# ScalarE in place of VectorE copies the first pass's down-projection results out of psum

## The diff under test

For visits below 23 the copy of a D step's psum slot moves from VectorE's walk of the list to ScalarE's, at the same place of the list. It gets a semaphore of its own (`yp_ev`), and who waits for the copy (TensorE for the psum slot, the store of `yst`) waits for that one. The wait for the store that frees `yst` moves along. The second pass's adds stay on VectorE.

```diff
+                yp_ev = sem("w_ypev")
...
-                vacated = {"s": es_done, "o": p_done, "turn": bt, "X": x_cp, "U": h_ev, "D": y_ev, "pv": pv_ev}
+                vacated = {"s": es_done, "o": p_done, "turn": bt, "X": x_cp, "U": h_ev, "D": yp_ev, "pv": pv_ev}
...
-                            s.wait_ge(y_ev, 8 * vis + st[2] + 1)
+                            if vis < NT:
+                                s.wait_ge(yp_ev, 8 * vis + st[2] + 1)
+                            else:
+                                s.wait_ge(y_ev, 8 * (vis - NT) + st[2] + 1)
...
-                        if before.get(st):
-                            t.wait_ge(vacated[before[st][0]], nth[before[st]] + 1)
+                        prior = before.get(st)
+                        if prior and prior[0] == "D" and prior[1] >= NT:
+                            t.wait_ge(y_ev, nth[prior] + 1 - 8 * NT)
+                        elif prior:
+                            t.wait_ge(vacated[prior[0]], nth[prior] + 1)
...
+                        elif kind == "D" and st[1] < NT:
+                            vis, j = st[1:]
+                            n, tl = divmod(j, 2)
+                            if n == 0 and vis:
+                                s.wait_ge(y_st[tl], 16 * vis)
+                            s.wait_ge(dn_mm, nth[st] + 1)
+                            s.activation(yst[tl][:, n * 256:(n + 1) * 256], slot(place[st]), AF.Copy).then_inc(yp_ev, 1)
...
-                            if n == 0 and vis >= NT:
-                                v.wait_ge(yp_ld[tl], 16 * (vis - NT + 1))
-                            elif n == 0 and vis:
-                                v.wait_ge(y_st[tl], 16 * vis)
-                            v.wait_ge(dn_mm, nth[st] + 1)
-                            if vis < NT:
-                                v.tensor_copy(yst[tl][:, cols], slot(place[st])).then_inc(y_ev, 1)
-                            else:
+                            if vis >= NT:
+                                if n == 0:
+                                    v.wait_ge(yp_ld[tl], 16 * (vis - NT + 1))
+                                v.wait_ge(dn_mm, nth[st] + 1)
                                 v.tensor_add(yst[tl][:, cols], yst[tl][:, cols], slot(place[st])).then_inc(y_ev, 1)
```

## What the kernel has to compute

```python
# attention: 16 heads of 64, blocks of 64 keys, running maximum, o divided by l at every block
s = jnp.einsum('bhnqd,bhkd->bhnqk', qb, kj) * scale
m_new = jnp.maximum(m, s.max(axis=-1))
p = jnp.exp(s - m_new[..., None])
alpha = jnp.exp(m - m_new)
l_new = alpha * l + p.sum(axis=-1)
o_new = (alpha[..., None] * o + jnp.einsum('bhnqk,bhkd->bhnqd', p, vj)) / l_new[..., None]

# mixture: 8 experts, 1024 -> 4096 -> 1024, two of them for each token
h1 = jnp.einsum('bth,efh->btef', x, w1) + b1
h1 = jax.nn.gelu(h1, approximate=False)
expert_outputs = jnp.einsum('btef,ehf->bteh', h1, w2) + b2
mixed_output = jnp.sum(topk_expert_outputs * topk_weights[..., None], axis=2)

x = x + attention(xn) + mixture(xn)
```

## Baseline

| what | value |
|---|---|
| time, median of 3 runs | 4014.87 us (4010.76 to 4025.72) |
| the profiled execution: its own time | 4027.97 us |
| its span on the slowest core, core 3 | 4026.2 us |
| span of the other cores | 3968.4 to 4003.9 us |
| granted TensorE clock, mean of core 3 | 0.939 |
| first pass's copies of D, first to last start | 1546.5 to 2743.7 us |
| busy of 300 us in 2100 to 2400: PE, DVE, ACT | 249.66, 240.62, 214.65 us |
| idle in 1700 to 2600: `es` exp on ACT, for DVE's row maximum | 185.7 us, 133 times |
| idle in 1700 to 2600: U matmuls on PE, for the D copy on DVE | 13.9 us, 11 times |

### Profiler output for the unedited kernel

One profiled execution on the slowest core, in us unless ns is written; L12 is line 12 of the kernel. 1 busy time (PEld: TensorE's weight loads), 2 busy tenths in 40 slices (PEclk: granted clock), 3 DMA queues, 4 the chain that ended last, 5 costly groups with the idle time before them and its releaser, 6 DMA issues. The chain is left out here.

```text
span 4026.2 us, 65591 instructions; the slowest of 8 cores (3968.4 to 4026.2 us)
## 1 busy us (share of the span) xinstructions
PE 3267.5 (81%) x22884; PEld 2136.9 (53%) x22884; DVE 2243.9 (56%) x3299; ACT 1867.7 (46%) x2286; POOL 779.7 (19%) x797
## 2 busy tenths in 40 slices
PE   5788776877967978888878878888878888888986
PEld 3335554655533436665555555556555555566652
DVE  4442111111156536777888778878777778871116
ACT  2201111111112115556767767777767767775540
POOL 2001221222111002222122212211111111112212
PEclk9899888889998989999999999999999999999988
DMA  7162687665265553674434463144645544448329
GB/s 176 43 148 94 131 151 144 138 132 117 91 176 200 116 146 79 144 141 101 101 72 106 92 127 80 40 98 108 131 100 129 119 101 104 102 108 168 94 89 342
DMA packets 185132, 491.08 MB, mean 122 GB/s; under 512 B 79623, under 2 KB 92583, under 8 KB 160240
## 3 DMA queue, kind: packets, MB, share of 16 engines
q0 software_dynamic: 94208, 264.28, 36.1%
q1 hardware_dynamic: 90608, 222.62, 16.2%
HBM read 1249.74 MB, written 134.74 MB: 344 GB/s over the span
## 5 line engine op out<-in xcount | busy, mean ns | idle before, releaser
L1616 PE MATMUL psum<-l_xgt,wA 128*128 128x256 bf16 x5888 | 773.4, 279 | 149.6 <-ACT hraw L1663 61.8
L1616 PEld LDWEIGHTS psum<-l_xgt,wA 128*128 128x128 bf16 x5888 | 577.3, 100 | 382.5 <-issue 221.2
L1628 PE MATMUL psum<-wA,l_h 128*128 128x256 bf16 x5888 | 720.1, 277 | 72.6 <-ACT hraw L1663 54.7
L1642 ACT ACTIVATE es<-psum,rn 128x1024 f32<-128x1024 f32 x512 | 571.7, 1117 | 439.6 <-DVE rn L1711 424.0
L137 POOL DMA_INDIRECT wA<-l1w,wrow x368 | 374.3, 1017 | 1909.5 <-PE psum L1616 1275.3
L1708 DVE TENSOR_REDUCE mx<-psum 128x16 f32<-128x1024 f32 x512 | 625.3, 1221 | 156.4 <-PE psum L1568 138.8
L1628 PEld LDWEIGHTS psum<-wA,l_h 128*128 128x128 bf16 x5888 | 578.1, 99 | 236.6 <-issue 121.2
L1717 DVE TENSOR_REDUCE sg<-es 128x16 f32<-128x1024 f32 x512 | 624.3, 1219 | 30.9 <-ACT es L1642 28.9
L1656 ACT ACTIVATE pt<-psum 128x1024 bf16<-128x1024 f32 x512 | 523.4, 1022 | 103.4 <-PE psum L1584 101.0
L1663 ACT ACTIVATE hraw<-psum,l_b 128x256 f32<-128x256 f32 x736 | 336.6, 477 | 185.5 <-PE psum L1616 179.9
L1584 PE MATMUL psum<-qa,ka 128*128 128x512 bf16 x1024 | 313.2, 388 | 86.4 <-ACT es L1642 79.9
(11 more groups left out here) (262 smaller groups left out, 3034.0 us busy)
## 6 DMA issues: line engine op xcount, KB each, us to landing
s_y<-e_y SPq DMA_DIRECT2D x46, 512.0 KB
s_yp<-l_y SPq DMA_DIRECT2D x46, 512.0 KB
l_y<-s_yp SPq DMA_DIRECT2D x46, 512.0 KB
s_y<-l_y SPq DMA_DIRECT2D x46, 512.0 KB
wA<-shared POOLq DMA_DIRECT2D x12, 1024.0 KB
s_xgt<-l_xgt SPq DMA_DIRECT2D x23, 512.0 KB
l_xgt<-s_xgt SPq DMA_DIRECT2D x23, 512.0 KB
n_xr<-x SPq DMA_DIRECT2D x16, 512.0 KB, 5.0
```

The costliest lines, as they stand in the source:

```text
L1616: mm = t.matmul(slot(place[st]), wA[:, w0:w0 + 128], xgt[vis % 2][:, k * 256:(k + 1) * 256], start=(k == 0), stop=(k == KT - 1))
L1628: mm = t.matmul(slot(place[st]), h[vis % 2][:, fm * 256 + tl * 128:fm * 256 + (tl + 1) * 128], wA[:, w0:w0 + 256], start=(fm == 0), stop=( ...
L1642: s.activation(es[n % 2][:], unit(place[("s",) + st[1:]]), AF.Exp, bias=rn[:, n % 4:n % 4 + 1]).then_inc(es_done, 1)
```

## On the chip

The edit cost 1.9% of the run time.

The kernel takes 4093.75 us, median of four runs, against 4015.85 us before: the ratio is 1.0186, with a 95% interval of 1.016 to 1.0213. One of the four took 4318.31 us, the others 4088.16 to 4094.61 us.

What follows compares the result with a forecast made beforehand. No engine full; the bound is the round trip score matmuls, VectorE row maximum, ScalarE exp, psum unit free, plus the list's fixed order. 57 + 57 - 40, about 70 us slower, gave 4080 us, range 4005 to 4150 us.

Steps and rivals of the forecast that it cites:

- Step 1: Three D steps behind Gelu, first pass: ScalarE's copies wait for Gelu's end, about 2.5 us a visit, 57 us slower.
- Step 2: D steps ahead of an exp: the exp starts 1.8 us later, 1 us of it lasting, 57 us slower.
- Step 3: VectorE in the first pass: 184 copies, 77 us, leave it, counted as 40 us of relief.
- VectorE's relief winning: VectorE's in-order work is the real limit, ScalarE's row-maximum waits shrink: about 3985 us; chance 0.15 for faster.
- ScalarE simply had too much work: Explanation tested in the follow-ups, not in the prediction: the loss goes by ScalarE's added work; no chance given.

## Afterwards

### Why the prediction was right: in the sum, not in its terms

The prediction was 4080 us, within 4005 to 4150 us, and slower with a chance of 0.74. The measured time is 4093.75 us, against 4015.85 us before. The direction and the main cause were right. Of the three terms one had the right wait but left out the clock, one was a cost that didn't appear, and one was a gain larger than any measured. That the total came so near is luck.

**The main cause.** Behind each Gelu of the first pass stand three down-projection steps, there to keep TensorE busy while ScalarE is shut for 6.2 us (two table loads of 1.28 us and 3.62 us of Gelu). That works only if VectorE empties their psum. After the change ScalarE does, in order, so the first copy waits for the end of Gelu, and TensorE stands still because the third step, or a pv step (the matmuls with the values) ahead of it, needs that slot: 110.0 us of waits in 23 visits on core 3. Part of that replaces older idling, so TensorE is idle 46.6 us more there, and its matmuls take 25.5 us longer at a lower clock: together 72.1 us. With only the first of the three copies on ScalarE, 23 of 184, the kernel took 4113.4 us against 4007.18 to 4017.98 us before. With the three back on VectorE and the other 115 on ScalarE the first pass took 1179.2 us, against 1193.4 us before the change and 1269.3 us after it.

**Step 1, the copies shut in behind Gelu: predicted +57 us, its waiting part right, its clock part missing.** I expected the third step 4.7 us later in each visit, less 2.47 us in which TensorE idled anyway; that is 2.2 us a visit and 51 us in 23 visits, where I wrote 2.5 and 57. Measured were waits of 4.8 us a visit before any older idling is taken off. With just these three steps on ScalarE the first pass of core 3 went from 1197.2 to 1283.1 us, 85.9 us more. TensorE was idle 253.6 us in it instead of 193.5, so 60.1 us are waiting. The other 25.8 us are the same matmuls taking longer, busy for 1029.5 instead of 1003.7 us, at a granted clock of 0.94 instead of 0.97. I had counted the stall and not what follows it: after one stall of 5.84 us a D step took 2.96 us instead of 1.91. The granted clock was 0.57 of full speed in the 5.54 us behind that stall, a mix of TensorE's two levels of 1.2 and 2.4 GHz, and 1.00 in the 5.8 us after. The kernel before had such a stretch too, 0.56 over 3.8 us behind 2.47 us of idling; the change made it longer. The Trainium skill (TensorE: Matmul & The Clock Gate, "Part 1: The HAM clock gate") says that the array runs at 1.2 GHz by default and when it has been idle, and at 2.4 GHz once it has been busy. The trace agrees.

**Step 2, down-projection copies queued ahead of an exp: predicted +57 us, the step that failed.** I read from one place in the trace that an exp would start 1.8 us later, and took 1 us of it as lasting. There are 46 such copies, not the 57 that I counted. With these alone on ScalarE the ratio was 0.9973 (0.9944 to 1.0001). The delay was real: ScalarE idled 44.6 us for the matmuls ahead of 39 of them, up to 1.98 us at once. But TensorE waited 46.5 us for exps on core 3, against 49.4 before. A later exp is a cost only if its psum unit or its result is the one that TensorE lacks next. The count of copies and the delay of each said nothing of that.

**Step 3, the relief of VectorE: predicted -40 us for all 184 copies, measured only for part of them.** With the five copies of a visit between up-projection steps moved, 115 in all, the first pass was 14 us shorter in the median of the cores (1179.2 against 1193.4). Moved on top of the three behind Gelu, the same 115 made it 17 us shorter (1286.1 to 1269.3). Both are the net of relief and of any delay of exps. What the relief is worth by itself was not separated; by these figures I estimate that it is well short of 40 us.

**The sum.** In first-pass lengths: -14 us for the five, then +90 us for the three (1179.2 to 1269.3), together +76 us, against a predicted 57 + 57 - 40 = 74, which the prediction rounded to about 70. It came out near by luck: the 57 us of an exp term that doesn't exist stood in for 33 us that were missing in step 1 (90 measured for 57, most of them the clock) and for 26 us of relief that didn't come (14 for 40).

**The rival mechanisms.** VectorE's relief winning, with the lost overlap caught up within each visit, would have given about 3985 us. Part of it came true: ScalarE's waiting for VectorE's row maxima fell from 185.7 to 117.0 us between 1700 and 2600 us. But the lost overlap isn't caught up: 23 such waits, as many as the first pass has visits, are left. That ScalarE simply had too much work is ruled out: 138 copies on it, all but the first two behind Gelu, took 4010.37 and 4022.74 us, and 23, only the first behind Gelu, 4113.4 us, where the kernel before took 4007.18 to 4017.98 us.

### What to carry to other kernels

When work is placed to run while an engine is shut in a long operation, check who empties its buffers: it must be a third engine. Here moving just the first of each three copies onto the shut engine undid the overlap (4113.4 us against 4007.18 to 4017.98). Count such a copy by whose slot is wanted before the long operation ends, not by its duration or by how many there are. Putting the long operation behind the copies only moved the stall to the next work whose psum that engine empties: the up-projection steps waited 101.9 us instead of 27.6, and the kernel stayed 1.017 times as long as before.

### What the runs showed of the hardware

- The clock's share of a stall: over the first pass of core 3 the same 7700 matmuls cost 25.5 us more of busy time (1003.68 to 1029.18 us), beside 46.6 us more of idling, at a mean granted clock of 0.94 for 0.97. So about a third of the loss is matmuls at the lower clock. I had not expected it.
- ScalarE's copy of 128x256 from psum without a bias takes 384 ns, and its copy of the same shape with a bias column 478 ns. The Trainium skill (ScalarE: Activation LUTs, "What ACT_TABLE_LOAD costs") gives 186 ns + 0.833 ns an element with immediates and 280 ns + 0.833 ns with a bias pointer. By that page I estimate 399 and 493 ns, each 15 ns above the trace; the measured times are the ones to use here.
- From the first table load at 2167.45 to the first copy at 2174.02 are 6.57 us, of which two loads of 1.28 us and Gelu fill 6.18 us, so that 0.39 us is left for all else. The Trainium skill (ScalarE: Activation LUTs, "What ACT_TABLE_LOAD costs") puts a change of table at about 2.66 us, 1283 ns of load and about 1380 ns of drain. The trace agrees on the load and not on the drain; what was measured decides.
